# A retention in 64-row groups, and a start that prepares only the first slot

## The chip, the cores and the metric

One Trainium2 chip, one of its cores. The metric is the time of one execution on the device, in microseconds. The kernel is written engine by engine: each engine runs its own list of instructions in order, and semaphores hold them together. The names are: TensorE (PE in the rows, PEld for its weight loads), VectorE (DVE), ScalarE (ACT), GpSimd (POOL) and SyncE (SP), which issues DMAs.

## What is computed

Eight sequences of 512 tokens with 256 features, all in float32. The first half is a retention with 16 heads of 16 features; queries come from the normalised `x`, keys and values both from `ctx`. The second half is a chain of three feed-forward blocks with 4-bit weights and LoRA parts.

```python
q = _xpos(split(layernorm(x)), downscale=False)
k = _xpos(split(ctx), downscale=True)
v = split(ctx)
scores = jnp.einsum('bhsd,bhtd->bhst', q, k) * D[None]    # D[n, m] = gamma_h ** (n - m), n >= m
out = jnp.einsum('bhst,bhtd->bhsd', scores, v)
x = x + jnp.tanh(g_xattn[0]) * out

h = layernorm(x)
for blk in range(3):                                       # w = (q / 7.5 - 1) * scale, plus LoRA
    y = gelu(layernorm(linear(h, 2 * blk)))
    h = linear(y, 2 * blk + 1) + h
x = x + jnp.tanh(g_ffn[0]) * h
```

## The kernel before

The eight sequences run as four pairs (`p`); the two sequences of a pair are its slots (`s`). A slot has four tiles of 128 tokens (`t`), and a unit `u = 4 s + t` is one tile of one slot, so a pair has eight units. A tile has two chunks of 64 tokens (`c`, `NC = 2`), and the 256 features make two halves of 128 (`f`, `NF = 2`), eight heads each.

**Queries and keys** are rotated with tables (`tab`) that hold the decay too, so that the retention needs only a causal mask inside a chunk and a running state from chunk to chunk. GpSimd makes the keys (`prepare_k`, L238 and L242, two instructions a tile) and, for pairs 1 to 3, the queries (`prepare_q`, L251 and L255). For pair 0 VectorE makes the queries (`prepare_first_q`, L525 and L535). TensorE turns both to features on the partitions (`transpose_qk`, L712), ScalarE copies them to `qT` and `kT` (`evacuate_qk`, L385 and L386), and SyncE spreads the queries by DMA into `q_wide`, in which each head has its own columns and zeros elsewhere (L193). `v_chunk` holds the values twice wide with zeros, once for each chunk (`spread_values`, L366).

**Retention**, for each unit and each half `f` (index `i = 2 u + f`): scores, two matmuls with all 128 feature rows and 512 moving columns, each to 64 partitions (L728); VectorE masks them into `sT` (L571); 8 matmuls with the values, tokens in the columns (L762), copied by ScalarE to `intra` (L358); the state update, 8 matmuls (L746), masked by VectorE to block diagonals (L583). At the end of a unit `to_tokens` puts together what comes from the state (L781) and from `intra` through the constant `pick` (L785), with tokens on the partitions. VectorE adds it to `x` with the row's gate (`residual_x1`, L592) and takes statistics (L543). GpSimd makes inverse deviations (`inverse_std`, L270 to L276), ScalarE normalises (L343), and TensorE transposes to `hT` (L792).

**Feed-forward**, per block and slot, alternating between the slots: linear 1 (L827, L828, L836), statistics, scaling (L350), transposes (L854), gelu twice (L376), the rest of its rounding (L604), linear 2 (L867, L873), the residual (L611). Beside it the next pair is prepared. GpSimd's list of a pair runs: inverse deviations of slot 0; keys of tiles 0 to 2 of the next pair's slot 0; inverse deviation of slot 1, first half; key tile 3; inverse deviation of slot 1, second half; then the blocks. The next pair's `x` and `ctx` are loaded by SyncE once `x1` of the same slot is complete (`x1_ready`, L199).

**Start.** Everything stands ahead of pair 0: both slots' queries and keys with their transposes, the biases (`bias_part`, L302), the weights: integers to floats on ScalarE (L467), times scale on VectorE (L680), plus the LoRA product of TensorE (L943), added on VectorE (L686, L689), then split into two rounded parts (`w2_hi` on ScalarE L479, `w2_lo` on GpSimd L324) or centred (L483). TensorE waits for all weights (L958) before the first scores.

## Time and profile before

| | us |
|---|---|
| median of three runs | 401.7 (400.59 to 402.12) |
| the profiled execution | 402.06, span of its instructions 400.0 |
| TensorE busy | 352.8 (88%), weight loads 250.3 (63%) |
| VectorE, ScalarE, GpSimd busy | 287.3, 204.4, 217.1 |
| start to the first scores | 45.69 |

The page's own lines of busy tenths, in 40 slices of 10 us each, show the four pairs by the rhythm of the other engines:

```profile
PE   0344499989999999989999999889999999999984
DVE  2799777689864877788856777789666777556655
POOL 7699901777778311878778114678777012223320
```

The chain that ended last is for 68% on TensorE:

```profile
PE 68%; DVE 16%; ACT 6%; DMA 3%; issue 3%; POOL 2%; SPq 0%; DVEq 0%; POOLq 0%; ACTq 0%
```

A busy share is an average over stages: a stretch in which TensorE leaves no gap and one in which it waits stand side by side, so the stages are read one by one below. In rows of the timeline a number in brackets at the end is the engine's idle time before the row, with what ended it.

### The profile page before, as it was taken

How to read it: one execution, taken by the hardware profiler on the slowest of the kernel's cores; microseconds unless marked ns; L12 is line 12 of the kernel's file. 1: busy time of each engine (PE TensorE's matmuls, PEld its weight loads, DVE VectorE, ACT ScalarE, POOL GpSimd, SP SyncE). 2: the span in 40 equal slices, each digit the busy share in tenths (PEclk: the TensorE clock that was granted, in tenths of full speed). 3: DMA queues.
4: the chain of work that ended last, by engine and by line, in shares of the span. 5: the costliest groups of instructions: out<-in, count | busy, mean ns of one | idle time of the engine just before them, and what ended most of it. 6: DMA issues, size and time to landing. Idle time of an engine off the chain costs nothing.

```text
span 400.0 us, 10117 instructions
## 1 busy us (share of the span) xinstructions
PE 352.8 (88%) x4152; PEld 250.3 (63%) x4152; DVE 287.3 (72%) x690; ACT 204.4 (51%) x397; POOL 217.1 (54%) x286
## 2 busy tenths in 40 slices
PE   0344499989999999989999999889999999999984
PEld 0222155668888555768887555678887455788772
DVE  2799777689864877788856777789666777556655
ACT  4446612366777503356767313367777203566561
POOL 7699901777778311878778114678777012223320
PEclk9999999999999999999999999999999999999999
DMA  8964212030030243030030423110020600000003
GB/s 258 374 154 85 32 24 87 27 106 2 0 54 0 32 131 109 2 106 0 2 54 0 89 75 108 38 69 2 6 47 2 157 5 4 2 0 2 1 2 105
DMA packets 17372, 23.51 MB, mean 59 GB/s; under 512 B 1837, under 2 KB 14253, under 8 KB 16942
## 3 DMA queue, kind: packets, MB, share of 16 engines
q1 hardware_dynamic: 16592, 22.03, 20.2%
q10 hardware_dynamic: 734, 0.83, 0.8%
q8 instruction: 33, 0.54, 0.6%
q14 instruction: 13, 0.11, 0.1%
HBM read 14.46 MB, written 4.19 MB: 47 GB/s over the span
## 4 chain that ended last, share of the span: by engine, by line
PE 68%; DVE 16%; ACT 6%; DMA 3%; issue 3%; POOL 2%; SPq 0%; DVEq 0%; POOLq 0%; ACTq 0%
PE bank L728 15%; PE bank L828 8%; PE bank L867 7%; PE bank L836 7%; PE bank L762 6%; PE bank L854 5%; PE bank L781 4%; PE bank L873 4%; PE bank L785 3%; DMA tab<-in_tables 3%; DVE u_lo L604 3%; ACT u_hi L376 3%; PE bank L827 3%; PE bank L792 2%; PE bank L746 2%
## 5 line engine op out<-in xcount | busy, mean ns | idle before, releaser
L270 POOL TENSOR_TENSOR ve<-mv,eps 128x2 f32<-128x2 f32 x64 | 15.9, 249 | 141.4 <-DVE mv L549 141.1
L728 PE MATMUL bank<-q_wide,kT 128*64 128x512 f32 x256 | 70.1, 622 | 7.7 <-DVE w L686 7.7
L543 DVE BATCH_NORM_STATS2 st<-bank 128x6 f32<-128x256 f32 x96 | 36.4, 420 | 28.0 <-PE bank L836 28.0
L828 PE MATMUL bank<-w,h 128*128 128x256 f32 x192 | 56.3, 380 | 0.0
L571 DVE TENSOR_TENSOR shared<-bank,const 128x512 f32<-128x512 f32 x64 | 44.1, 690 | 16.1 <-PE bank L728 15.8
L272 POOL TENSOR_TENSOR rs<-ve,minus_half 128x2 f32<-128x2 f32 x64 | 52.7, 823 | 5.0
L350 ACT ACTIVATE zn<-bank,rs 128x256 f32<-128x256 f32 x96 | 40.1, 470 | 29.5 <-POOL rs L272 29.5
L358 ACT ACTIVATE u_exact<-bank 128x256 f32<-128x256 f32 x32 | 12.3, 384 | 83.3 <-PE bank L762 83.3
L836 PE MATMUL bank<-w,h 128*128 128x256 f32 x192 | 53.9, 379 | 0.0
L238 POOL TENSOR_TENSOR k_prod<-ctx,tab 128x512 f32<-128x512 f32 x32 | 41.6, 1301 | 14.9 <-DMA ctx<-in_ctx 14.8
L762 PEld LDWEIGHTS bank<-shared,v_chunk 128*32 128x32 f32 x1024 | 17.4, 110 | 51.5 <-DVE shared L571 27.3
L376 ACT ACTIVATE u_hi<-bank,vec 128x512 fp32r<-128x512 f32 x48 | 34.7, 773 | 22.8 <-PE bank L854 22.8
L611 DVE SCALAR_TENSOR_TENSOR h<-bank,vec,h 128x512 f32<-128x512 f32 x48 | 33.8, 745 | 12.5 <-PE bank L873 12.5
L867 PE MATMUL bank<-u_hi,w_hi 128*128 128x512 f32 x96 | 42.0, 438 | 0.7 <-ACT u_hi L376 0.7
L604 DVE TENSOR_TENSOR u_lo<-u_exact,u_hi 128x512 fp32r<-128x512 f32 x48 | 32.3, 697 | 13.5 <-ACT u_exact L376 13.5
L867 PE MATMUL bank<-u_hi,w_lo 128*128 128x512 f32 x96 | 37.9, 395 | 0.0
L836 PEld LDWEIGHTS bank<-w,h 128*128 128x128 f32 x192 | 34.9, 190 | 3.9
L712 PE MATMUL bank<-const,qr 128*128 128x128 f32 x64 | 14.4, 312 | 25.5 <-POOL kr L242 16.5
L376 ACT ACTIVATE u_exact<-bank,vec 128x512 f32<-128x512 f32 x48 | 34.7, 780 | 0.0
L828 PEld LDWEIGHTS bank<-w,h 128*128 128x128 f32 x192 | 29.1, 192 | 8.6
L854 PE MATMUL bank<-const,zn 128*128 128x128 f32 x192 | 29.1, 274 | 1.9 <-ACT zn L350 1.9
L251 POOL TENSOR_TENSOR q_prod<-qr,tab 128x512 f32<-128x512 f32 x24 | 30.6, 1276 | 0.0
(81 smaller groups left out, 696.4 us busy)
## 6 DMA issues: line engine op xcount, KB each, us to landing
x<-in_x SPq DMA_DIRECT2D x8, 512.0 KB, 3.6
ctx<-in_ctx SPq DMA_DIRECT2D x8, 512.0 KB, 4.7
q_wide<-qT SPq DMA_DIRECT2D x64, 64.0 KB, 2.4
out<-zn SPq DMA_DIRECT2D x8, 512.0 KB, 4.5
tab<-in_tables SPq DMA_DIRECT2D x2, 1024.0 KB, 11.1
shared<-in_scales SPq DMA_DIRECT2D x2, 768.0 KB
x<-in_qweights SPq DMA_DIRECT2D x1, 1024.0 KB, 14.7
zn<-in_qweights SPq DMA_DIRECT2D x1, 512.0 KB, 14.0
```

The lines of the kernel that those rows point to most:

```text
L238: pool.tensor_tensor(k_prod[:, t % 2], ctx[:, s, t, :].unsqueeze(1).broadcast_to([P, 2, D]), tab[:, t, 2:4, :], ALU.mult).then_inc(k_mul, 1)
L272: pool.tensor_tensor(rs[:, s, d], ve[:, s, d], minus_half[:, 0:2], ALU.pow).then_inc(ln_rs, 1)
L350: act.activation(zn[:, s, 2 * d + i, :], bank[2 * s + d][:, i * D:(i + 1) * D], ACT.Identity, scale=rs[:, s, d, i:i + 1]).then_inc(zn_read ...
L376: act.activation(dst[:, f, :], bank[4 + 2 * s + f][:, :], ACT.Gelu, bias=vec[:, 1, blk, f:f + 1], scale=vec[:, 0, blk, f:f + 1]).then_inc( ...
L571: dve.tensor_tensor(sT[:, i % 2], bank[i % 2][:, :].rearrange("p (h n) -> p h n", h=HH), causal.unsqueeze(1).broadcast_to([P, HH, C]), ALU ...
L604: dve.tensor_tensor(u_lo[:, f], u_exact[:, f], u_hi[:, f].bitcast(F32), ALU.subtract).then_inc(u_lo_ready[f], 1)
L728: last = pe.matmul(bank[i % 2][c * C:(c + 1) * C, :], kT[:, s, f, cols], q_wide[:, s, f, :, cols], start=True, stop=True)
L762: last = pe.matmul(bank[2 + u % 2][32 * j:32 * (j + 1), g * C:(g + 1) * C], v_chunk[:, s, t, head].rearrange("p c e -> p (c e)"), sT[:, i ...
L828: pe.matmul(out, hT[s][:, 0, t * P:(t + 1) * P], w1[:, blk, 0, :], start=False, stop=False, skip_group_check=True)
L836: last = pe.matmul(out, hT[s][:, 1, t * P:(t + 1) * P], w1[:, blk, 1, :], start=False, stop=True, skip_group_check=True)
L854: last = pe.transpose(bank[4 + 2 * s + f][:, t * P:(t + 1) * P], zn[:, s, t, f * P:(f + 1) * P], ident)
L867: pe.matmul(bank[2 * s + f][:, :], w[:, blk, k, f * P:(f + 1) * P], u_hi[:, k, :], start=(i == 0), stop=False)
```

## The change

**Retention.** A unit is now worked as a whole. Scores take 64 feature rows at a time (`GROUPS = 2`): the queries of even and odd heads stand in `q_two`, the keys in `k_head` as two masked copies, and each matmul has 64 rows, 128 columns out and 128 moving. The two row groups write to two banks. The values come with two heads side by side in `v_pair`; the state is made straight from `kr` and `ctx` in 64 by 64 blocks and every chunk's state keeps its own place. The output has the features on the partitions, ScalarE copies it (`outT`), and two transposes bring it to tokens. The order within a unit is written out anew on TensorE and VectorE.

**Start.** Only slot 0 of pair 0 is prepared ahead. Slot 1's queries, the biases and the weights stand beside the retention of pair 0 (`prepare_beside_first` on ScalarE and VectorE, `transpose_qk(0, T + u, bank[7])` and `lora_product` on TensorE). The product with the scales moves from VectorE to GpSimd. The integers have a buffer of their own (`q_int`). GpSimd's `w2_less_high` stands in pair 0 behind the inverse deviations of slot 0 and ahead of the keys.

```diff
             def spread_queries(p, s):
-                sp.wait_ge(t_ev, 2 * UNITS * p + 2 * T * (s + 1))
-                for h in range(HH):
-                    rows = slice(h * HD, (h + 1) * HD)
-                    sp.dma_start(q_wide[rows, s, :, h, :], qT[rows, s]).then_inc(wide_in[s], 16)
+                for half in range(2):
+                    cols = slice(half * S // 2, (half + 1) * S // 2)
+                    sp.wait_ge(t_ev, 3 * (UNITS * p + T * s + T // 2 * (half + 1)))
+                    for r in range(P // PAIR_W):
+                        rows = slice(r * PAIR_W, (r + 1) * PAIR_W)
+                        sp.dma_start(q_two[rows, s, :, r % 2, cols], qT[rows, s, :, cols]).then_inc(two_in[half][s], 16)
...
             load_x(0, 0)
-            load_tables(0)
+            load_table(0)
             load_ctx(0, 0)
-            load_tables(1)
+            for t in range(1, T):
+                load_table(t)
             load_x(0, 1)
             load_ctx(0, 1)
-            sp.dma_start(q_int, q_d[:, 0:8, :]).then_inc(q_in, 16)
-            sp.dma_start(q_int2, q_d[:, 8:12, :]).then_inc(zn_moved, 16)
+            sp.dma_start(q_int[:, :, :], q_d).then_inc(q_in, 16)
...
             def pair(p, more):                                 # GpSimd
                 for d in range(2):
                     inverse_std(p, ln_event(0, 0, d))
+                for b in range(BLOCKS) if p == 0 else []:
+                    w2_less_high(b)
                 for t in range(T - 1) if more else []:
                     prepare_k(p + 1, 0, t)
...
-            pool.memset(q_wide[:, 0].rearrange("p f h s -> p (f h s)"), 0.0).then_inc(wide_zero, 1)
+            pool.memset(q_two[:, :, :, :, :].rearrange("p s f j n -> p (s f j n)"), 0.0).then_inc(two_zero, 1)
...
+            for l in range(LAYERS):
+                pool.wait_ge(w_deq, l + 1)
+                for k in range(NF):
+                    pool.tensor_tensor(weight(l)[:, k], weight(l)[:, k], w_scale[:, k, l * D:(l + 1) * D],
+                                       ALU.mult).then_inc(w_scaled, 1)
...
             def pair(p, more):                                 # ScalarE
                 for u in range(UNITS):
-                    evacuate_intra(p, u)
+                    if u == UNITS - 1:
+                        if p == 0:
+                            for b in range(BLOCKS):
+                                split_w2(b)
+                                centre_w1(b)
+                        evacuate_h(p, 0, 0)
+                    evacuate_out(p, u)
+                    if p == 0:
+                        prepare_beside_first(u)
...
                 act.activation(qT[:, s, :, cols], halves[:, 0:NF], ACT.Copy).then_inc(t_ev, 1)
-                act.activation(kT[:, s, :, cols], halves[:, NF:2 * NF], ACT.Copy).then_inc(t_ev, 1)
+                keys = halves[:, NF:2 * NF].rearrange("p f (c n) -> p f c n", c=NC)
+                for a in range(2):
+                    act.activation(k_head[:, s, :, NC * t:NC * (t + 1), a, :], keys, ACT.Identity,
+                                   scale=const[:, C_HEAD + a:C_HEAD + a + 1]).then_inc(t_ev, 1)
...
             def pair(p, more):                                 # VectorE
+                for r in range(GROUPS):
+                    evacuate_scores(p, 0, r)
+                for u in range(UNITS):
+                    s, t = u // T, u % T
+                    evacuate_state(p, s, NC * t)
+                    if u + 1 < UNITS:
+                        evacuate_scores(p, u + 1, 0)
+                    if t < T - 1:
+                        evacuate_state(p, s, NC * t + 1)
+                    if u + 1 < UNITS:
+                        evacuate_scores(p, u + 1, 1)
+                    if u >= 1:
+                        residual_x1(p, u - 1)
+                        x1_statistics(p, u - 1)
+                    if p == 0:
+                        prepare_beside_first(u)
...
+            def prepare_beside_first(u):                       # VectorE
+                if u < T:
+                    if u % 2 == 0:
+                        x_statistics(0, 1, u)
+                    prepare_first_q(1, u, 1)
+                if u == 1:
+                    centre_bias()
+                for l in range(2 * (u - T), 2 * (u - T) + 2) if T <= u < T + LAYERS // 2 else []:
+                    add_lora(l)
...
-                for c in range(NC):
-                    cols = slice(t * P + c * C, t * P + (c + 1) * C)
-                    last = pe.matmul(bank[i % 2][c * C:(c + 1) * C, :], kT[:, s, f, cols], q_wide[:, s, f, :, cols],
-                                     start=True, stop=True)
+                for f in range(NF):
+                    for c in range(NC):
+                        chunk = NC * t + c
+                        for r in range(GROUPS):
+                            rows = slice(GROUP_W * r, GROUP_W * (r + 1))
+                            col = (NC * f + c) * 2 * C
+                            last = pe.matmul(score_bank(u, r)[:, col:col + 2 * C],
+                                             k_head[rows, s, f, chunk].rearrange("p a n -> p (a n)"),
+                                             q_two[rows, s, f, :, chunk * C:(chunk + 1) * C], start=True, stop=True,
+                                             skip_group_check=True)
...
+                if s == 0 and k == 0:                          # update_state
+                    pe.wait_ge(t_ev, 3 * (UNITS * (p + 1) if p >= 1 else T))
+                    if p >= 1:
+                        pe.wait_ge(o_ev, 2 * SLOTS * p)
...
+                        last = pe.matmul(bank[4 + u % 2][rows, f * P + c * C:f * P + (c + 1) * C], state[rows, s, chunk, f, :],
+                                         qT[rows, s, f, chunk * C:(chunk + 1) * C], start=(c == 0 and f == 0), stop=(c == 1),
+                                         skip_group_check=True)
...
             def pair(p, more):                                 # TensorE
+                scores(p, 0)
+                for u in range(UNITS):
+                    s, t = u // T, u % T
+                    update_state(p, s, NC * t)
+                    if u + 1 < UNITS:
+                        scores(p, u + 1)
+                    out_from_state(p, u, 0)
+                    if t < T - 1:
+                        update_state(p, s, NC * t + 1)
+                    out_from_scores(p, u)
+                    out_from_state(p, u, 1)
+                    if u == UNITS - 1:
+                        h_half_to_features(p, 0)
+                    if u >= 1:
+                        to_tokens(p, u - 1)
+                    if p == 0 and u < T:
+                        pe.wait_ge(t_ev, 3 * (T + u))
+                        transpose_qk(0, T + u, bank[7])
+                    for l in range(2 * (u - T), 2 * (u - T) + 2) if p == 0 and T <= u < T + LAYERS // 2 else []:
+                        lora_product(l)
+                h_half_to_features(p, 1)
                 to_tokens(p, UNITS - 1)
...
             def lora_product(l):
+                if l == 0:
+                    pe.wait_ge(lora_in, 32)
+                    pe.wait_ge(t_ev, 3 * UNITS)
+                else:
+                    pe.wait_ge(w_ready, 2 * l)
```

## Rows read from the trace of the kernel before

**Rows 1.** Busy time by stretch, all engines; us and busy time (instructions), clock, DMA.
```profile
45.69:49.30 3.61, 3.61 (x9) 0.76 (x9) 0.84 (x2) 3.61 (x9) 2.92 (x3) 1.00 0.45 69
...
85.14:135.14 50.00, 48.98 (x277) 40.09 (x277) 36.42 (x88) 37.48 (x75) 39.28 (x50) 1.00 0.09 19
135.14:172.63 37.49, 36.36 (x757) 21.22 (x757) 28.49 (x72) 10.79 (x23) 13.09 (x22) 1.00 0.33 91
...
310.76:342.89 32.13, 32.12 (x737) 18.13 (x737) 23.84 (x55) 8.62 (x18) 3.27 (x9) 1.00 0.21 52
```

**Rows 2.** TensorE in order of time, pair 0: start, us, engine, line, operation.
```profile
58.85 0.43 PE L762 MATMUL bank<-shared,v_chunk 128*32 128x64 f32 x16
59.10 0.31 PE L746 MATMUL bank<-v_chunk,kr 128*32 128x32 f32 x16
59.34 1.08 PE L728 MATMUL bank<-q_wide,kT 128*64 128x512 f32 x4
60.34 0.43 PE L762 MATMUL bank<-shared,v_chunk 128*32 128x64 f32 x16
...
60.83 0.66 PE L781 MATMUL bank<-shared,qT 128*64 128x128 f32 x8
...
62.74 0.43 PE L762 MATMUL bank<-shared,v_chunk 128*32 128x64 f32 x16
```

**Rows 3.** VectorE in order of time, retention of pair 1.
```profile
146.96 0.69 DVE L571 TENSOR_TENSOR shared<-bank,const 128x512 f32<-128x512 f32 x1
147.57 0.41 DVE L583 TENSOR_TENSOR shared<-bank,const 128x256 f32<-128x256 f32 x1
...
149.51 0.48 DVE L592 SCALAR_TENSOR_TENSOR x<-bank,row_gate,x 128x256 f32<-128x256 f32 x1 [0.52 <-PE bank L785]
150.03 0.43 DVE L543 BATCH_NORM_STATS2 st<-x 128x6 f32<-128x256 f32 x1
```

**Rows 4.** VectorE, GpSimd and TensorE in order of time, pair 1; last row pair 0.
```profile
153.28 0.48 DVE L592 SCALAR_TENSOR_TENSOR x<-bank,row_gate,x 128x256 f32<-128x256 f32 x1 [0.51 <-PE bank L785]
...
159.21 1.28 POOL L238 TENSOR_TENSOR k_prod<-ctx,tab 128x512 f32<-128x512 f32 x1 [3.31 <-DMA ctx<-in_ctx]
...
165.34 0.20 POOL L270 TENSOR_TENSOR ve<-mv,eps 128x2 f32<-128x2 f32 x1
...
170.13 0.20 POOL L270 TENSOR_TENSOR ve<-mv,eps 128x2 f32<-128x2 f32 x1 [1.43 <-DVE mv L549]
...
172.63 1.09 PE L792 MATMUL bank<-const,zn 128*128 128x128 f32 x8 [1.04 <-ACT zn L343]
...
85.14 1.09 PE L792 MATMUL bank<-const,zn 128*128 128x128 f32 x8 [1.28 <-ACT zn L343]
```

**Rows 5.** TensorE in order of time: LoRA products, first scores of two pairs.
```profile
18.62 2.10 PE L943 MATMUL bank<-shared 32*128 32x256 f32 x12
...
45.69 3.68 PE L728 MATMUL bank<-q_wide,kT 128*64 128x512 f32 x8 [7.69 <-DVE w L686]
...
135.14 1.94 PE L728 MATMUL bank<-q_wide,kT 128*64 128x512 f32 x8
```

**Rows 6.** All engines in order of time, the start.
```profile
6.53 1.08 DVE L661 BATCH_NORM_STATS2 bias_st<-zn 65x6 f32<-65x256 f32 x3 [5.27 <-DMA zn<-in_bias]
...
12.41 0.75 DVE L535 TENSOR_TENSOR qr<-q_prod 128x256 f32<-128x256 f32 x2
...
19.44 2.96 DVE L525 SCALAR_TENSOR_TENSOR q_prod<-x,minus_mean,tab 128x512 f32<-128x512 f32 x2
...
25.68 0.66 PE L712 MATMUL bank<-const,qr 128*128 128x128 f32 x2 [0.32 <-issue]
...
34.22 1.41 DVE L525 SCALAR_TENSOR_TENSOR q_prod<-x,minus_mean,tab 128x512 f32<-128x512 f32 x2
...
41.69 0.41 DVE L689 SCALAR_TENSOR_TENSOR w<-bank,w 128x256 f32<-128x256 f32 x1
...
46.38 3.74 POOL L324 TENSOR_TENSOR w_lo<-w,w_hi 128x512 fp32r<-128x512 f32 x3 [0.71 <-ACT w_hi L479]
```

More of the change, by code:

```diff
@@ new lines, in out_from_scores @@
+                for f in range(NF):
+                    for c in range(NC):
+                        for j in range(2):
+                            for r in range(GROUPS):
+                                pair_of_heads = 2 * r + j
+                                col = ((NC * f + c) * 2 + j) * C
+                                dst = f * P + c * C
+                                pe.matmul(bank[4 + u % 2][PAIR_W * pair_of_heads:PAIR_W * (pair_of_heads + 1), dst:dst + C],
+                                          v_pair[:, s, NC * t + c, P // PAIR_W * f + pair_of_heads].rearrange("p a e -> p (a e)"),
+                                          sT[:, u % 2, r, col:col + C],
+                                          start=(t == 0 and f == 0 and c == 0), stop=(t == 0 and c == 0), skip_group_check=True)
@@ L787, in to_tokens @@
+            def to_tokens(p, u):
+                pe.wait_ge(out_ev, UNITS * p + u + 1)
+                for f in range(NF):
+                    last = pe.transpose(bank[4 + u % 2][:, (NF + f) * P:(NF + f + 1) * P], outT[:, u % 2, f, :], ident)
                 last.then_inc(tok_ps, 1)
```

390 lines of the change are left out of this document (177 added, 213 removed).

## The prediction, made before the result was known

> **What bounds the kernel now.** I read four views in this order: busy time by stretch, TensorE in order of time inside a retention, the other engines' rows beside it, and what ended TensorE's idle time. The stretches [rows 1] show a start of 45.69 us before the first scores. Each of the first three pairs then has a retention with its first linear layer (37.49 us in pair 1, up to the transposes of slot 1) and a feed-forward stretch (50.00 us, TensorE 48.98 busy, which the change leaves alone); the last pair's retention takes 32.13 us. TensorE leaves no idle time there.
>
> A unit is 128 tokens of one slot. Between the same matmul of one unit and the next lie 62.74 - 58.85 = 3.89 us [rows 2]: scores 1.0 twice, product of scores and values 0.25 twice, state 0.24 twice, then 62.74 - 60.83 = 1.91 for what L781 and L785 do and the second scores, so about 0.95 for the former (all differences of starts). VectorE spends per unit two score evictions at 0.61 from start to start, two state evictions at 0.41, the residual 0.51 and the statistics 0.47 [rows 3], with 0.4 more for aggregates in every second unit: about 3.2 us with waits, so it is close behind.
>
> A third bound can't be seen in the busy shares. Pair 1's next context is asked for once x1 of slot 0 is complete (153.28 + 0.48 = 153.76). GpSimd starts its keys at 159.21, is through three tiles at 165.34, does the first inverse deviation of slot 1, a fourth tile, and then waits 1.43 us for VectorE's statistics at 170.13; the transposes follow at 172.63, after 1.04 us of idle TensorE [rows 4]. So this chain lasts 172.63 - 153.76 = 18.87 us and can't be shorter than 18.87 - 1.43 = 17.44, however fast the second half of a retention is.
>
> **Steady retention after the change.** Scores: 8 matmuls per unit of 64 rows, 128 columns out and 128 moving, in place of four with 512 moving. Today two of them run beside each other, to two halves of the partitions, and a pair holds TensorE 60.34 - 59.34 = 1.0 [rows 2]. The new ones are a quarter as long each; if the two row groups run beside each other, four such pairs need 4 x 0.22 = 0.88, plus start: 1.0 in place of 2.0. If they don't, 1.9. The trace has one case of row groups: three LoRA products with 32 rows each, two matmuls of 256 each, in 2.10 us in the start [rows 5]. That is as long as one product alone would be at the slow pace shown there (below), so the groups did overlap; I take 1.0. The state update keeps 8 instructions where there were 16 and 64 columns instead of 32 (0.24), the product of scores and values keeps its 16 matmuls (0.5), the two products with the state take 0.24 each (half the moving columns of L781, a bit more than a quarter of 0.95 each), and two transposes replace L785: 0.22, two of the eight that take 1.09 at 85.14 [rows 4]. Sum 1.0 + 0.48 + 0.5 + 0.48 + 0.22 = 2.7, with 0.3 for more changes of tile form: 3.0. VectorE's state eviction falls from 256 to 128 columns, 0.41 to about 0.28, an estimate by its columns. The loop between both (tokens land 0.2, residual 0.51, statistics 0.47 or 0.83, state 0.3, TensorE's state, products and transposes 1.3) gives 2.8 to 3.2. I take 3.15 per unit, 0.74 less than 3.89; bounds 2.9 and 3.6.
>
> **Pairs 1 and 2.** Scores wait for three copies per tile on ScalarE in place of two, 0.55 later at the end of the stage, which TensorE's own transposes of h cover (0 to 0.5). The state update now also waits for the output of slot 1, behind it in TensorE's queue stand scores(1) and all that follows; VectorE's evictions stand behind the same output today, so it costs 0 to 0.3. Following the fill, x1 of slot 0 is complete 17.0 us after the first scores, against 153.76 - 135.14 = 18.62 now: -1.6. From there the GpSimd chain holds: -1.43 at most, and TensorE stands idle about 4 us in front of the slot 1 transposes. Together -3.0 a pair, -6.0 for two (bounds -1.5 and -4 each).
>
> **Pair 3** prepares nothing. Units 0 to 6 give 7 x 0.74, the tail 0.6: -5.8 (bounds -2 and -8).
>
> **The start.** The two q_wide clears become one of a quarter of the elements in all, VectorE takes over the clear of v_pair before x has landed, the bias work leaves, the tables come in four parts. But VectorE's queries of tiles 2 and 3 (the product alone 2.96 us for two tiles beside GpSimd's keys, against 1.41 at 34.22) still end near 25, and their transposes follow at 25.68 [rows 6]. The four query copies of the first half stand in SP's queue behind the weight and scale loads; I let them land by then (0 to 3 us later). Scores start at S = 26.5 in place of 45.69: -19.2 at this point.
>
> **Pair 0, where it is given back.** TensorE's unit u < 4 ends with transposes of slot 1's tile u and waits for its query, which VectorE makes at the end of its own unit u. So both run in turn: transposes 0.44 (four of the eight in 1.09 [rows 4]), state 0.24, scores 1.0, landing 0.2, then on VectorE two evictions and a state 1.5, wait for tokens 0.4, residual and statistics 1.0, query 1.1 (half of 1.41 and of 0.75 [rows 6]): 5.9 a unit. Unit 0 has a fill of 4.4, x statistics 1.5 and the query 1.2: 7.1. The next three: 17.7, plus x statistics 1.6, an aggregate 0.4, a query beside GpSimd's scaling 0.9, and the rest of the bias work (1.08 for its first part [rows 6], about 2.2 in all, nearly all of it hidden beside TensorE's 1.9): 20.9. In units 4 to 6 each LoRA product waits for the addition before it (0.85 and 0.2 on TensorE, 0.8 or 0.68 on VectorE, from 0.41 for half a layer [rows 6]): 7.0, 5.7 and 6.1. The last weight is ready at W = S + 46 (a little is saved by the shorter token step). Then, all in program order: ScalarE's split 0.7 and GpSimd's subtraction 1.25 [rows 6], three key tiles 6.13, an inverse deviation with a fourth tile 3.36 (170.13 - 1.43 - 165.34), and 2.5 from the last inverse deviation to the transposes [rows 4]: 13.9. GpSimd does its three subtractions and four tiles ahead of slot 1's deviations, so TensorE, done with linear 1 near S + 53, waits some 7 us. Slot 1's transposes begin at 26.5 + 46 + 13.9 = 86.4, now 85.14 [rows 4]: +1.3, so the 19.2 are gone already.
>
> Beside this stands the clock. The same eight score matmuls took 3.68 us at 45.69, after 7.69 us of idleness, and 1.94 at 135.14 [rows 5]: the lengths are those of 1.2 and of 2.4 GHz, though the granted clock reads 1.00 in the stretch [rows 1]. The new kernel begins its scores after the same thin work: +2.4 for the fill at the slow level, and in units 0 to 6 the turns could stay slow. All of it slow would add 7 in units 1 to 3 and 9 in units 4 to 6. I take +3 in all (0 to +18). Pair 0: +4.3 (bounds -4 and +18).
>
> The Trainium skill ("TensorE: Matmul & The Clock Gate", Why this matters for your kernels) advises against gaps of more than about 3 us between bursts, as the clock falls back; this trace agrees for 7.69 us of idleness. By that rule the 4 to 7 us gaps ahead of slot 1's transposes would cost up to what rows 5 show for one restart.
>
> **Sum**, against the profiled execution (402.06, span 400.0): 4.3 - 6.0 - 5.8 = -7.5, so a span of 392.5 and 394.6 us timed. The median of the runs is 0.36 below the profiled one; I forecast 394.5.
>
> **Rivals.**
> A. The turns in pair 0 are slow, at 1.2 GHz throughout: +18 in place of +3 gives 409; it decides against the change from about +10 (402) on. For it: every transpose and product of today's start is at the slow pace. Against: at that pace TensorE would be busy for some 6 of 8 us a unit, and today's scores are at the fast pace once TensorE works without a break (1.08 for four at 59.34 [rows 2]).
> B. Writes of two row groups to one PSUM bank. The two products with the state go to both halves of one bank's partitions from two row groups. If they run one after the other, each adds 0.21, 0.43 a unit: a period of 3.6, +1.8 in pairs 1 and 2, +3 in pair 3, +2 in pair 0, so 403. The Trainium skill ("TensorEngine Tiling (Array Packing)", Gotcha 1: PSUM Pressure) says that different row tiles cannot use the same bank at the same time. No row here shows two row groups on one bank.
> C. The row groups of the scores don't overlap: 0.9 more a unit, +7 in pair 3 and pair 0, +4 in pairs 1 and 2: 416. The LoRA row speaks against it.
> D. The turns and the key chain cost less than reckoned (GpSimd idle sooner, VectorE's work filling TensorE's turns): pair 0 at -4, the others at their good bounds: 380 to 388.
>
> **How the numbers follow.** Forecast case (388 to 400) 0.48, A 0.17, B 0.12, C 0.06, D 0.17. A measurement of this kernel tells 0.5% (2 us) from no change. Faster by over 0.5% (below 399.7): the forecast case nearly whole, D, a third of B: 0.67. Within: 0.11. Slower: A, C and half of B: 0.22. The range reaches from D's middle to A's end: 383 to 409.
>
> **What the profile would show.** Right: scores starting at 26 to 29; in pair 0 a unit of 5.5 to 7 us with TensorE waiting for VectorE's query or addition; slot 1's transposes of pair 0 not before 84, with TensorE idle for several us ahead of them and GpSimd's keys unbroken before; about 4 us of the same idleness in pairs 1 and 2, none in pair 3; 3.0 to 3.3 us a unit in pair 3 and 26 to 27 us from its scores to linear 1. Wrong: score matmuls whose eight starts span 1.7 us (C), gaps between the state products (B), GpSimd idle before slot 1's deviations in pairs 1 and 2 (the chain does not bind, and the gain is larger), or pair 0's transposes before 80.

## The result, and the profile after

The changed kernel takes 431.97 us (median of four runs, 429.68 to 436.05) against 401.44 us: 1.077 times as long, 95% interval 1.067 to 1.087. The forecast of 394.5 had the other sign, and its range ended at 409. The profiled execution (434.24 us) has a span of 432.4 us, 39.9 over the 392.5 of the prediction's sum. Times here are medians of all executions of a kernel, and ratios leave out those that lie over 1.5% above its fastest one (one each of e2 and e12, two of e11).

From the page of the changed kernel: TensorE's busy tenths and its granted clock, in 40 equal slices of 10.8 us.

```profile
PE   0215666998779998998799989987999899999994
PEclk9999656556769999999999999999999999999999
```

In the kernel before the clock row is 9 throughout. Now slices 5 to 12 (43 to 130 us, pair 0) read 5 to 7. By stretch, changed kernel (window, its length in us, then busy time and instructions of TensorE, weight load, VectorE, ScalarE, GpSimd; clock, DMA share, GB/s):

```profile
0.00:37.63 37.63, 4.11 (x17) 3.00 (x17) 15.10 (x22) 8.33 (x18) 22.08 (x26) 1.00 0.78 229
37.63:86.61 48.98, 35.82 (x425) 27.87 (x425) 25.27 (x69) 15.11 (x31) 15.27 (x21) 0.64 0.12 33
86.61:112.00 25.39, 23.29 (x249) 17.86 (x248) 10.81 (x32) 9.56 (x20) 6.65 (x8) 0.57 0.01 2
174.72:209.63 34.91, 31.60 (x653) 25.63 (x653) 26.77 (x72) 11.38 (x25) 13.20 (x24) 1.00 0.34 104
209.63:260.75 51.12, 49.02 (x277) 40.11 (x277) 36.86 (x88) 39.78 (x84) 39.07 (x49) 1.00 0.06 14
346.88:375.28 28.40, 27.53 (x633) 22.61 (x634) 21.49 (x56) 8.41 (x19) 3.27 (x9) 1.00 0.18 54
```

The last three answer to [rows 1]: pair 1's retention fell from 37.49 to 34.91, its feed-forward rose from 50.00 to 51.12, pair 3's retention fell from 32.13 to 28.40. So the new retention is the faster one. The loss lies in pair 0: from 86.61 to 112.00 us TensorE was busy for 23.29 of 25.39 us and ran at 0.57 of full speed.

Changed kernel, TensorE in order of time, start and pair 0 (start, us, line, operation, idle time before it and what ended it):

```profile
37.63 2.08 PE L788 MATMUL bank<-q_two,k_head 64*128 64x128 f32 x16 [14.09 <-DMA q_two<-qT]
45.92 0.66 PE L766 MATMUL bank<-const,qr 128*128 128x128 f32 x2 [2.60 <-issue]
...
65.69 0.66 PE L766 MATMUL bank<-const,qr 128*128 128x128 f32 x2 [4.30 <-issue]
...
95.54 2.07 PE L1022 MATMUL bank<-shared 32*128 32x256 f32 x4 [0.94 <-DVE w L725]
98.16 2.08 PE L788 MATMUL bank<-q_two,k_head 64*128 64x128 f32 x16
...
121.53 1.97 PE L860 MATMUL bank<-const,zn 128*128 128x128 f32 x8 [4.65 <-ACT zn L364]
```

The scores of a unit (listed x16) take 2.08 us in seven of pair 0's eight units and 1.16 in pairs 1 to 3, and a LoRA product takes 2.07 where the fast level gives 1.12. The first scores stood 14.09 us for their query copies. SyncE's own rows and VectorE's last weight, changed kernel:

```profile
6.23 1.32 SPq L227 DMA_DIRECT2D q_int<-in_qweights  x1
7.60 5.06 SPq L231 DMA_DIRECT2D shared<-in_scales  x2
18.36 9.14 SPq L205 DMA_DIRECT2D q_two<-qT  x8
```

```profile
106.96 0.69 DVE L721 TENSOR_TENSOR w<-bank,w 128x512 f32<-128x512 f32 x1 [1.30 <-PE bank L1022]
```

With these the 39.9 us divide without a rest. S is the start of pair 0's first scores and W the end of the last weight; the forecast's +3 for the clock is counted in S to W:

| step | forecast | measured | difference |
|---|---|---|---|
| S | 26.5 | 37.63 | +11.1 |
| S to W | 46 + 3 | 107.65 - 37.63 = 70.0 | +21.0 |
| W to slot 1's transposes | 13.9 | 121.53 - 107.65 = 13.9 | 0.0 |
| feed-forward of pair 0 | 50.0 | 174.72 - 121.53 = 53.2 | +3.2 |
| retentions of pairs 1 and 2 | -3.0, -3.0 | -2.6, -3.1 | +0.3 |
| feed-forwards of pairs 1 and 2 | 0 | +1.1, +1.1 | +2.2 |
| pair 3 | -5.8 | -3.7 | +2.1 |

### The profile page after: what moved, and what is told of

Read it like the earlier page. It is cut to its first block, busy times and chain, and to the rows that moved or that the text cites. A ratio compares the mean times of both kernels' runs of the same rounds, so it can differ in the third digit from the quotient of the medians.

```text
span 432.4 us, 9283 instructions
## 1 busy us (share of the span) xinstructions
PE 358.3 (83%) x3736; PEld 287.5 (66%) x3736; DVE 274.1 (63%) x681; ACT 217.7 (50%) x444; POOL 213.3 (49%) x297
## 4 chain that ended last, share of the span: by engine, by line
PE 44%; ACT 15%; POOL 15%; DVE 10%; DMA 8%; issue 5%; SPq 1%; POOLq 0%; DVEq 0%; ACTq 0%
PE bank L788 8%; POOL k_prod L250 6%; PE bank L934 4%; DMA ctx<-in_ctx 4%; PE bank L809 4%; DMA q_two<-qT 4%; PE bank L844 4%; PE bank L825 4%; POOL rs L284 4%; POOL kr L254 3%; PE bank L895 3%; ACT zn L371 3%; ACT k_head L413 3%; PE bank L903 3%; DVE u_lo L643 3%
## 5 line engine op out<-in xcount | busy, mean ns | idle before, releaser
L616 DVE TENSOR_TENSOR sT<-bank,const 128x512 f32<-128x512 f32 x64 | 43.2, 685 | 34.6 <-PE bank L788 34.6
L895 PE MATMUL bank<-w,h 128*128 128x256 f32 x192 | 57.5, 387 | 0.0
L788 PE MATMUL bank<-q_two,k_head 64*128 64x128 f32 x512 | 44.1, 321 | 15.3 <-DMA q_two<-qT 14.1
L903 PE MATMUL bank<-w,h 128*128 128x256 f32 x192 | 53.9, 379 | 0.0
L788 PEld LDWEIGHTS bank<-q_two,k_head 64*128 64x128 f32 x512 | 37.4, 220 | 18.6 <-DMA q_two<-qT 14.5
L250 POOL TENSOR_TENSOR k_prod<-ctx,tab 128x512 f32<-128x512 f32 x32 | 40.9, 1279 | 12.9 <-DMA ctx<-in_ctx 12.9
L401 ACT ACTIVATE u_hi<-bank,vec 128x512 fp32r<-128x512 f32 x48 | 35.1, 790 | 19.2 <-PE bank L921 19.2
L643 DVE TENSOR_TENSOR u_lo<-u_exact,u_hi 128x512 fp32r<-128x512 f32 x48 | 32.7, 693 | 17.8 <-ACT u_exact L401 17.6
L809 PE MATMUL bank<-ctx,kr 64*64 64x64 f32 x448 | 31.9, 251 | 0.6 <-DVE state L623 0.6
## 6 DMA issues: line engine op xcount, KB each, us to landing
q_int<-in_qweights SPq DMA_DIRECT2D x1, 1536.0 KB, 16.4
```

Of the source, the lines that this page charges most:

```text
L250: pool.tensor_tensor(k_prod[:, t % 2], ctx[:, s, t, :].unsqueeze(1).broadcast_to([P, 2, D]), tab[:, t, 2:4, :], ALU.mult).then_inc(k_mul, 1)
L401: act.activation(dst[:, f, :], bank[4 + 2 * s + f][:, :], ACT.Gelu, bias=vec[:, 1, blk, f:f + 1], scale=vec[:, 0, blk, f:f + 1]).then_inc( ...
L616: dve.tensor_tensor(sT[:, u % 2, r].rearrange("p (g n) -> p g n", n=C), score_bank(u, r)[:, :].rearrange("p (g n) -> p g n", n=C), causal. ...
L643: dve.tensor_tensor(u_lo[:, f], u_exact[:, f], u_hi[:, f].bitcast(F32), ALU.subtract).then_inc(u_lo_ready[f], 1)
L788: last = pe.matmul(score_bank(u, r)[:, col:col + 2 * C], k_head[rows, s, f, chunk].rearrange("p a n -> p (a n)"), q_two[rows, s, f, :, chu ...
L809: last = pe.matmul(state_bank[GROUP_W * g:GROUP_W * (g + 1), f * GROUP_W:(f + 1) * GROUP_W], kr[keys, s, t, col:col + GROUP_W], ctx[keys, ...
```

## The experiments

All are edits of the changed kernel. Ratios are to the kernel before, run on the same chip. S is the start of pair 0's first scores, T that of slot 1's transposes in pair 0. A turn is what each of pair 0's units 0 to 3 ends with: TensorE waits for a query tile of slot 1 that VectorE makes, and transposes it.

| kernel | us | ratio, 95% interval | S | S to T |
|---|---|---|---|---|
| before | 401.4 | | 45.7 | 39.5 |
| changed | 432.0 | 1.077 (1.067 to 1.087) | 37.6 | 83.9 |
| e1 weights after copies | 417.8 | 1.040 (1.036 to 1.044) | 23.5 | 81.9 |
| e4 slot 1's queries ahead | 416.3 | 1.037 (1.033 to 1.041) | 38.2 | 65.5 |
| e3 whole start ahead | 397.1 | 0.990 (0.986 to 0.993) | 46.9 | 39.2 |
| e2 filler | 423.5 | 1.051 (1.042 to 1.059) | 38.1 | 72.4 |
| e6 more filler | 435.4 | 1.085 (1.081 to 1.089) | 37.6 | 83.2 |
| e5 e1 and more filler | 426.6 | 1.062 (1.057 to 1.067) | 29.2 | 84.1 |
| e10 e1 and less filler | 414.3 | 1.032 (1.027 to 1.037) | 24.8 | 77.9 |
| e11 e5 with thin filler | 446.6 | 1.104 (1.097 to 1.111) | 29.0 | 106.1 |
| e7 e3, keys later | 396.3 | 0.988 (0.985 to 0.991) | 47.0 | 37.4 |
| e8 e7, weights sooner | 397.5 | 0.991 (0.988 to 0.994) | 46.6 | 39.4 |
| e9 e8, scales on ScalarE's queue | 407.1 | 1.015 (1.013 to 1.017) | 54.8 | 37.2 |
| e12 e7 and filler | 397.8 | 0.993 (0.988 to 0.997) | 46.8 | 37.2 |

**e1: the loads behind the copies.**

```diff
+sp.wait_ge(two_zero, 1)
+spread_queries(0, 0)
 sp.dma_start(q_int[:, :, :], q_d).then_inc(q_in, 16)
 for k in range(NF):
     sp.dma_start(w_scale[:, k, :], ...)
-sp.wait_ge(two_zero, 1)
-for s in range(SLOTS):
-    spread_queries(0, s)
+spread_queries(0, 1)
```

> Only SyncE's order changes: the weight integers and scales are asked for behind slot 0's query copies instead of ahead of them. Theory 1 (the first scores, at 37.6 us, wait for the query copies because these stand behind the weight loads in the queue): first scores at 23 to 26 us, and about 12 us off the whole, 419 to 422 us, since everything behind them in pair 0 keeps its length. Rival (something else paces pair 0, the weights above all, which now land later): first scores early, but slot 1's transposes of pair 0 stay near 121 us and the time stays at 430 to 432.

Measured 417.75 us, 14.2 less, a little below the expected 419. TensorE in order of time, e1:

```profile
23.50 2.08 PE L788 MATMUL bank<-q_two,k_head 64*128 64x128 f32 x16
26.13 1.67 PE L788 MATMUL bank<-q_two,k_head 64*128 64x128 f32 x16
31.74 0.66 PE L766 MATMUL bank<-const,qr 128*128 128x128 f32 x2 [2.60 <-issue]
```

The wait for the copies is gone and the whole of it reaches the end: S to T falls by 2.0 only, although the weights are now asked for 21 us later. The second row also shows the level rising within one unit, after which a wait of 2.60 us follows and the next scores are at 2.08 again (33.38).

**e4 and e3: how much of the preparation stands ahead.** e4 makes slot 1's queries, their transposes and its values ahead of pair 0; the biases and weights stay beside it. e3 puts these ahead too, with the LoRA products in banks 0 to 5. What is left of the change in e3 is the new retention and the small parts of the new start: GpSimd's product with the scales, the tables in four loads, the buffer of the integers.

```diff
 # e4, VectorE; the same move on ScalarE and TensorE
-for t in range(0, T, 2):
-    x_statistics(0, 0, t)
-    prepare_first_q(0, t)
+for s in range(SLOTS):
+    for t in range(0, T, 2):
+        x_statistics(0, s, t)
+        prepare_first_q(s, t)
 # e3, in addition, TensorE
+for l in range(LAYERS):
+    lora_product(l)
+pe.wait_ge(w_ready, 2 * LAYERS)
 for p in range(PAIRS - 1):
```

> One part of the start is undone: slot 1's queries, keys, transposes and values of pair 0 are prepared ahead of the first scores; biases and weights stay beside the retention. Theory 1 and 2 together: VectorE has 14 us of nothing to do ahead of the first scores, so these stay near 38 us; units 0 to 3 lose their turns, 37.7 us become 16 to 24, and the total is 412 to 420 us. Rival (only the LoRA turns of units 4 to 6 and the clock matter): over 427 us.

> The new retention alone: slot 1, the biases and the weights of pair 0 are prepared ahead of the first scores, as in the kernel before, each LoRA product in a bank of its own. Theory (the start is what costs; the retention itself gains 2.6, 3.1 and 3.7 us in pairs 1 to 3 and as much in pair 0, less 1.1 a feed-forward stretch): first scores at 46 to 52 us, 391 to 398 us in all. Rival (the retention form is itself the loss, for instance by its low clock): above 405 us.

Measured 416.34 and 397.12 us, both within the range of their theory. S to T falls from 83.9 to 65.5 to 39.2: slot 1's queries beside the retention cost 18.4 us, the weights and biases another 26.3, and both together save only 46.9 - 37.6 = 9.3 of start. With e1's order of loads the start saves 46.9 - 23.5 = 23.4, and still pair 0 costs 81.9 - 39.2 = 42.7 more: e1 is 20.6 us slower than e3. e3 itself, the new retention with a start of 46.9 (before 45.7), is faster than the kernel before by 1.0%.

**e2, e6: full-array filler in the waits of pair 0.** It takes nothing away and adds work, in matmuls whose result nobody reads: 24 ahead of the first scores, 5 ahead of each of slot 1's four query transposes, 2 ahead of the third and the fifth LoRA product (e6: 24, 10, and 6 ahead of all but the first).

```diff
+def fill(n):
+    for _ in range(n):
+        pe.matmul(bank[7][:, 0:256], ident, const[:, 0:256], start=True, stop=True)
 ...
 pe.wait_ge(t_ev, 3 * (T + u))
+fill(5)
 transpose_qk(0, T + u, bank[7])
```

> TensorE gets work that nobody reads, on all 128 rows and columns, where it waits in pair 0: 24 products with the identity (256 columns, f32) ahead of the first scores, 5 ahead of each of slot 1's query transposes, 2 ahead of every second LoRA product. Theory 2 (pair 0 is long because TensorE runs at 1.2 GHz there): eight-pair score groups fall from 2.08 to 1.16 us and the stretch from the first scores to the last LoRA addition from 70 to 48 to 54 us, so 412 to 418 us in all. Rival (the turns between VectorE and TensorE are long by their waits, not by the clock): the filler costs its own time and the total stays at 430 or grows to 440.

> The changed kernel, its loads in the order in which it has them, with e2's filler made longer in the turns where the slow level came back: 24 ahead of the first scores as in e2, 10 (was 5) ahead of each query transpose of slot 1, 6 ahead of each of the six LoRA products (was 2 ahead of three). First scores stay at 38.1. Theory (the level follows from the waits and the thin products): the level stays fast through pair 0, slot 1's transposes 60 to 66 us behind the first scores (e2 72.4, the changed kernel 83.9), total 411 to 417. Rival (the filler only occupies TensorE): more filler is more time, 68 matmuls more at 0.22 to 0.43 us, those that stand on the chain give 425 to 435.

e2, TensorE in order of time:

```profile
25.01 13.20 PE L966 MATMUL bank<-const 128*128 128x256 f32 x48 [1.49 <-ACT k_head L413]
38.14 1.16 PE L788 MATMUL bank<-q_two,k_head 64*128 64x128 f32 x16
...
59.38 0.44 PE L766 MATMUL bank<-const,qr 128*128 128x128 f32 x2 [2.10 <-DVE qr L579]
...
60.34 1.54 PE L788 MATMUL bank<-q_two,k_head 64*128 64x128 f32 x16
...
73.72 1.22 PE L1029 MATMUL bank<-shared 32*128 32x256 f32 x4 [1.16 <-DVE w L725]
75.48 2.08 PE L788 MATMUL bank<-q_two,k_head 64*128 64x128 f32 x16
```

e2 is 8.5 us faster than the changed kernel with more work in it: 423.45. Added work alone doesn't shorten a kernel; the rival, in which the waits and not the clock make the turns long, had 430 and more. The scores are at 1.16 in five of the first six units, and the transposes of its turns begin at S + 6.6, 12.9, 21.2 and 29.5, where the changed kernel has 8.3, 17.1, 28.1 and 37.7. The level fell after a wait of 2.10 us (59.38) and again among the LoRA products, after one of 1.16; the last two units have their scores at 2.08. For that the total is above the expected 412 to 418, and S to W is 58.6 in place of 48 to 54.

e6 then held the level in all eight units, and its total of 435.4 is that of the rival (425 to 435), 18 us above the theory. The filler had been sized wrongly: each is listed as two matmuls and takes 0.44 us at the fast level, not 0.22. The 70 behind S are some 31 us of TensorE's time, against about 15 us of waits. What the fast level gives is here paid again in filler.

**e5, e10: both causes at once.** e1's order of loads with filler: e5 4 ahead of the scores, 10 a turn, 6 for a LoRA product; e10 0, 5 and 3 (in both only the last five of the six LoRA products have it).

> The changed kernel with both suspected causes taken away: SyncE asks for the int4 weights and the scales behind slot 0's query copies, and TensorE fills its waits in pair 0 with full-array matmuls into bank 7 that nobody reads (4 ahead of the first scores, 10 ahead of each of the four query transposes of slot 1, 6 ahead of each of the six LoRA products: 80 of them, 0.22 us each at the fast level, 0.43 at the slow). Theory (the copies behind the loads, and the clock in pair 0, are the whole of the miss): first scores at 24.5 (e1 23.5, plus a filler of 1), scores x16 at 1.16 in nearly all eight units, slot 1's transposes 62 to 68 us behind the first scores instead of 81.9, total 398 to 404. Rival (what pair 0 lacks is engine time on VectorE, ScalarE and GpSimd; the slow pace only follows from it): transposes 78 to 84 us behind the first scores, total 413 to 420. If the slow level comes back in the LoRA units as in e2: between them, 404 to 413.

> e5 with less filler: none ahead of the first scores, 5 (was 10) ahead of each of the four query transposes, 3 (was 6) ahead of each LoRA product. A filler matmul of e5 took 0.44 us (it is two passes, listed x2), twice what I had set down, so e5's 74 behind the first scores were 31 us of TensorE's time; the waits that they covered are 2.3 to 4.3 and 0.9 to 1.2 us. Theory (pair 0 at the fast level needs no more than before's engines give it, the rest of e5 was filler): first scores at 23.5, S to slot 1's transposes 84.05 - 20*0.44 - 18*0.44 = 67, if the level holds, total 401 to 406. If the slow level comes back between: 72 (as e2), total 406 to 411. Rival (pair 0 stays long at the fast level for another reason): 76 or more, total over 413.

Both totals lie above the theory's range, 426.64 also above the rival's (413 to 420), and 414.32 with S to T at 77.9 where the rival had been put (over 413, 76 or more). e5's 70 fillers behind S are again some 31 us, so its total decides nothing. What e5 gives is a LoRA unit at the fast level, with every piece visible. TensorE in order of time, e5:

```profile
66.86 1.12 PE L1029 MATMUL bank<-shared 32*128 32x256 f32 x4
69.15 4.51 PE L966 MATMUL bank<-const 128*128 128x256 f32 x12 [1.17 <-DVE w L725]
73.58 1.13 PE L1029 MATMUL bank<-shared 32*128 32x256 f32 x4
...
77.96 2.76 PE L966 MATMUL bank<-const 128*128 128x256 f32 x12
80.64 1.13 PE L1029 MATMUL bank<-shared 32*128 32x256 f32 x4
```

From one unit's first product to the next: 80.64 - 66.86 = 13.78, less 4.51 and 2.76 of filler: 6.5; the unit after gives 92.56 - 80.64 - 2.86 - 2.75 = 6.3. The prediction had 7.0, 5.7 and 6.1 for such units. The changed kernel takes 92.53 - 81.59 = 10.9 for one. Both are lower ends, as filler also gives VectorE and ScalarE time to get ahead. In e10 the level came and went (the first scores and those at 49.09 and 67.14 are at 2.08), and a unit's filler was longer than the waits it covered, so it doesn't test the rival cleanly either. In part the rival is right: what is estimated further below for the fast level, 50 us from S to W and 13.9 from there, is still far above e3's 39.2. So filler shows, by e2, that the level is one of the causes, and it is a poor cure.

**e11: the same filler, a quarter of the array.** `bank[7][0:64, 0:256], ident[0:64, 0:64], const[0:64, 0:256]` in e5's fill.

> e5 with the same 84 fillers on a quarter of the array (64 rows by 64 columns of weights, 256 columns of data). It tells apart what holds TensorE's level in pair 0. Theory (a quarter-filled product doesn't hold it up, as the 64-row retention of the changed kernel didn't at 0.62 of full speed while it was busy for 54.76 of 70.02 us): scores x16 at 2.08 in most of the eight units, fillers 0.87 each, pair 0 longer than in e5 by 30 to 50 us, total 455 to 480. Rival (only waits let it fall; any work without a gap holds it): as e5, scores at 1.16 and a total of 424 to 430.

446.57 us, between the range of the theory and that of the rival. First TensorE in order of time, e11, then its busy time by stretch, and the same 20 us of e5.

```profile
77.81 2.08 PE L788 MATMUL bank<-q_two,k_head 64*128 64x128 f32 x16
83.11 5.38 PE L966 MATMUL bank<-const 64*64 64x256 f32 x12
91.43 5.38 PE L966 MATMUL bank<-const 64*64 64x256 f32 x12 [0.94 <-DVE w L725]
```

```profile
40.00:60.00 20.00, 20.00 (x280) 14.15 (x281) 13.34 (x40) 11.19 (x24) 5.30 (x8) 1.00 0.20 54
60.00:80.00 20.00, 18.84 (x148) 12.02 (x148) 8.47 (x21) 3.07 (x6) 10.54 (x15) 0.76 0.22 67
80.00:100.00 20.00, 19.06 (x104) 10.96 (x104) 4.25 (x12) 2.46 (x5) 0.00 (x0) 0.50 0.00 1
```

```profile
80.00:100.00 20.00, 18.12 (x194) 13.67 (x192) 6.74 (x22) 5.60 (x12) 2.54 (x2) 1.00 0.00 1
```

Neither theory holds whole. Without a wait thin work kept the fast level for 20 us (units 2 to 4 at 1.16), as it does in pairs 1 to 3. After the first wait among the LoRA products (1.17 us, up to 70.16) it fell, and from 71.0 to 90.4 us the granted clock is 0.50 with TensorE busy all the time, so no second wait held it down. In e5 the level fell after the same wait too: the filler behind it takes 4.51 us, the next one 2.76. But there it was back before that filler ended, and two later waits of 0.94 us behind full-array work left it at 1.00 (73.7 to 99 us). So both count: a wait lets the level go, and with this thin work behind it the level doesn't come back soon.

**e7, e8, e9: what binds e3.** All three start from e3. e7 moves GpSimd's third key tile of the next pair between the two inverse deviations of slot 1, where the fourth stood, and the fourth into the feed-forward; e8 also converts the weights earlier on ScalarE; e9 also has the scales asked for by ScalarE's queue, behind its tanh.

```diff
 # e7, GpSimd
-for t in range(T - 1) if more else []:
+for t in range(T - 2) if more else []:
     prepare_k(p + 1, 0, t)
 for d in range(2):
     inverse_std(p, ln_event(0, 1, d))
     if more and d == 0:
-        prepare_k(p + 1, 0, T - 1)
+        prepare_k(p + 1, 0, T - 2)
 ...
     inverse_std(p, ln_event(blk + 1, s, 1))
+    if more and (blk, s) == (0, 0):
+        prepare_k(p + 1, 0, T - 1)
```

> e3 (new retention, everything prepared ahead of pair 0) with one thing changed: GpSimd does the third of the next pair's four key tiles behind the inverse deviations of slot 1's first half (it did three ahead of them) and the fourth behind those of the first linear layer's first products, so that slot 1's gate to the h transposes stands behind 2 to 3 key tiles of 2.05 us instead of 4. Theory (the key chain sets slot 1's transposes in pairs 0 to 2, where TensorE waits 1.2 to 1.8 us ahead of them): the waits go, 1.2 to 1.8 us in each of three pairs, total 392 to 394. Rival (the fourth key tile then delays GpSimd's inverse deviations inside the feed-forward by as much as it gave): 396 to 399.

> e7 with ScalarE's six conversions of the int4 weights put ahead of the last two evacuations of the prologue, where it waits 3.3 and 3.7 us for TensorE; in e3 they began at 36.97, GpSimd then waited 3.64 us for the first, scaled until 46.07, and the first scores came at 46.91. Theory (the prologue is a chain through GpSimd's twelve scalings of 0.69 us): first scores 3 to 3.6 us sooner, at 43.5, total 3 to 3.6 us below e7, 388.5 to 391. Rival (slot 0's copies or the biases are last then): 0 to 1.5 us below e7.

> e8 with the two loads of scales asked for by ScalarE (at about 12 us, behind its tanh) in place of SyncE. In e8 the weights were converted at 34.05, but GpSimd stood 3.71 us until 37.49 before it scaled, released by no engine in the trace; what is left is the scales' transfer, behind the 1.5 MB of int4 weights on SyncE's queue. Theory (the queue order sets the start): GpSimd scales from 33.8 (the end of its gate rows), first scores at 42.9 instead of 46.56, total 3 to 4 us below e8, 393.5 to 395. Rival (the DMA engines, not the order, are full until 37): first scores within 0.7 of e8's, total 397 to 398; slot 0's inputs, with which the scales then compete, could also put it back by 1 to 2.

e7: 396.31 us, 0.8 below e3, within the scatter of both. Both sides of its rival are in the trace: pair 2's retention fell from 34.88 to 33.43 us and its feed-forward rose from 51.12 to 52.48; TensorE's waits of 1.8 ahead of slot 1's transposes became 1.0 and 0.4. The key chain binds, but what is moved is only paid elsewhere. e8 brought nothing (397.54, first scores 46.56 in place of 46.96): GpSimd began its scalings at 37.49, in e7 at 37.86, although the integers were converted at 34.05. e9 asked for the scales sooner and lost 9.6 us. GpSimd in order of time, e8 and then e9:

```profile
37.49 8.23 POOL L342 TENSOR_TENSOR w<-w,shared 128x256 f32<-128x256 f32 x12 [3.71 <-issue]
```

```profile
36.28 1.26 POOL L245 TENSOR_TENSOR k_prod<-ctx,tab 128x512 f32<-128x512 f32 x1 [13.70 <-DMA ctx<-in_ctx]
```

Slot 1's context came 13.70 us late, so the first scores stood at 54.79. That the scales' transfer holds e8's start is inferred from this; e9 couldn't show the gain. Its six runs spread from 402.1 to 407.9 us, and the profiled one is at the low end. The Trainium skill ("DMA: Bandwidth & Descriptors", Issuing engines are not separate DMA queues) says that transfers asked for by different engines run on the same 16 DMA engines and interleave. e9 agrees: on another queue the scales were a rival of SyncE's loads, where on SyncE's own they stood behind them; the integers took 33.1 us to land in place of 16.3, and the context ahead of them came late.

**e12: filler in e7's wait ahead of the first scores.** Ten full-array matmuls once the last evacuation is done.

> e7 with ten full-array matmuls into bank 7, which nobody reads, in the 7.20 us that TensorE stands ahead of the first scores (39.76 to 46.96). In e7 the first two units run at the slow level after that wait (scores x16 2.08, unit starts 46.96, 49.59, 53.83, 58.10), in pair 1 the same units at the fast one (135.94, 137.41, 140.34, 143.75). Theory (the wait lets the level fall, full-array work in it brings it back, at no cost while it ends before 46.96): the first three units take 7.8 us instead of 11.1, total 392 to 394, 3.3 us below e7. Rival (the filler outlasts the wait or the level doesn't rise): total 396 to 400.

397.80 us, no gain over e7's 396.31. TensorE in order of time, e12:

```profile
38.60 4.58 PE L1032 MATMUL bank<-const 128*128 128x256 f32 x20
46.82 1.19 PE L791 MATMUL bank<-q_two,k_head 64*128 64x128 f32 x16 [3.63 <-DVE w L724]
48.55 2.08 PE L791 MATMUL bank<-q_two,k_head 64*128 64x128 f32 x16
```

The filler was at the fast level and ended 3.63 us too soon. Unit 0's scores still came at 1.19, unit 1's at 2.08 (e7 has 2.08 in both): the fall arrived after the wait, in the work behind it.

## Why the prediction was wrong

**What bounds the kernel.** Right. VectorE's period and the key chain are where they were put: from x1 of slot 0 (its last residual ends at 192.51) to slot 1's transposes in pair 1 the changed kernel takes 17.12 us, forecast 17.44.

**A unit.** Within its bounds, with each part put too short. Changed kernel, TensorE in order of time, pair 3:

```profile
351.28 1.16 PE L788 MATMUL bank<-q_two,k_head 64*128 64x128 f32 x16
...
354.69 1.16 PE L788 MATMUL bank<-q_two,k_head 64*128 64x128 f32 x16
...
358.11 1.16 PE L788 MATMUL bank<-q_two,k_head 64*128 64x128 f32 x16
359.20 0.45 PE L844 MATMUL bank<-qT,state 64*64 64x64 f32 x8
359.57 0.65 PE L825 MATMUL bank<-sT,v_pair 128*32 128x64 f32 x32
360.16 0.45 PE L844 MATMUL bank<-qT,state 64*64 64x64 f32 x8
360.54 0.44 PE L854 MATMUL bank<-const,u_exact 128*128 128x128 f32 x2
360.91 0.45 PE L809 MATMUL bank<-ctx,kr 64*64 64x64 f32 x8
361.29 1.16 PE L788 MATMUL bank<-q_two,k_head 64*128 64x128 f32 x16
```

The stretch from 358.11 to 361.29 closes a slot and has one state update in place of two; it takes 3.18. Those with all parts take 3.41 and 3.42 (351.28 to 354.69 to 358.11), and the mean from 351.28 to 367.96 is 3.34, where 3.15 had been forecast. Scores take 1.09 from start to start (forecast 1.0), each state product 0.38 (0.24), the product with the values 0.59 (0.5), the transposes 0.37 (0.22), each state update 0.38 (0.24). That is 3.57 for 2.7; 0.14 come back where a product and an update run through each other, and the 0.3 added for changes of tile form covered only part of the rest.

Rival C (no overlap of the row groups) is out: the eight score matmuls of a unit take 1.09, not the 1.7 that C gives. Rival B is not settled. A state product's 0.38 lies between the forecast's 0.24 and B's 0.45, and a unit's 3.41 between 3.15 and 3.6. The state updates, whose matmuls come from one row group, take 0.38 as well, which speaks against the shared bank as the reason, but no run gave the products a bank each.

**Pairs 1 and 2.** Right in the retentions: -2.6 and -3.1 for -3.0. TensorE idles 1.78 ahead of the transposes and not 4. x1 of slot 0 was complete 17.8 us behind the first scores, not 17.0, and TensorE's own units were longer; the key chain sets the end all the same. The feed-forwards, which were to stay, grew by 1.1 each. Two of TensorE's waits in pair 1's, changed kernel (waiter, releaser, us in total, times, longest):

```profile
PE bank L921 <- ACT zn L371: 1.2, 1, 1.2
PE bank L788 <- ACT k_head L413: 0.4, 1, 0.4
```

The first was 0.4 in the kernel before; the spread of the values ahead of that scaling takes 1.28 in place of 1.06. The second is the third copy per tile on ScalarE, for which 0 to 0.5 had been allowed. No run here undid either alone.

**Pair 3.** Mis-sized by 2.1. The starts of unit 0's and unit 7's scores lie 21.08 us apart, before 26.29: -5.2, the 7 x 0.74 of the forecast. That it fits so well is partly luck: 0.59 of it are four transposes of slot 0's normalised tokens, which the kernel before did ahead of unit 7's scores (334.01) and the changed kernel does in the tail (373.17). The tail from there to linear 1 went from 5.84 to 7.32, where 0.6 less was taken. The old kernel's unit 7 also has its scores in two halves, the second at 338.49, 1.44 us after the first, so the two tails don't begin at the same point of a unit.

**The first step that failed: "I let them land by then (0 to 3 us later)".** The four query copies did stand in SyncE's queue behind the weight and scale loads, as the prediction itself said, and S came 11.1 us late, not 0 to 3. Their wait is longer than that, 14.09 us: slot 0's last transposes were through at 23.5, about 3 us sooner than reckoned, so 3 of the 14 don't show in S. The kernel before asks for its first copies only at 27.55 us, so no row priced copies right behind the loads, and the upper end should then have been the loads' whole transfer: 1.5 MB of integers and twice 768 KB of scales, of which the integers alone took 16.4 us to land in the changed kernel. e1 moved the copies alone and had 14.2 us back.

**The second: "I take +3 in all (0 to +18)".** The mechanism was rival A, with 0.17 of the chance. The turns themselves were right. With the fast level in most of them e2 begins them at S + 6.6, 12.9, 21.2 and 29.5 (the last one part slow). The forecast has 7.1 and 13.0 for the first two and 28.0 for the last. e5's LoRA units are 6.5 and 6.3 once their filler is taken off. The changed kernel's fourth turn is at 37.7 and its LoRA units take 10.9. With e2's 29.5 and e5's way from its fourth turn to the last weight (99.36 - 63.15 = 36.2, less 15.7 of filler, 20.5) S to W would be 50 at the fast level, measured 70.0. So the level costs about 20, an estimate pieced together from two kernels and rather an upper end, of which 3 were taken; rival A's own term (7 + 9 + 2.4) had the right size. Some 4 us are the turns' own. No run has pair 0 at the fast level throughout without filler, so what is shown is that the level costs much (e2); how much is estimated.

A's evidence was weighed wrongly. Against it stood that today's scores are fast once TensorE works without a break; but the turns are breaks. They wait 2.60, 2.27, 4.30 and 3.04 us for a query and 0.94 to 1.16 for a weight, and this was in the forecast's own reckoning of the turns. It also counted that TensorE would be busy for 6 of 8 us at the slow pace; it was busy for 35.82 of 48.98 and for 23.29 of 25.39 us, and the granted clock was 0.64 and 0.57 all the same. The rule of the Trainium skill ("TensorE: Matmul & The Clock Gate", Why this matters for your kernels) against gaps over about 3 us had been applied to the wait ahead of slot 1's transposes alone. e12's 3.63 us agree with it. The measurement goes beyond the rule where the level fell after shorter waits: 2.60 us in e1, 2.10 and 1.16 in e2.

**The wait ahead of slot 1's transposes.** The 13.9 us from the last weight came out at 13.88, TensorE idle for 4.65 of them and not 7: it was done with linear 1 at 116.88, 9.2 us behind the last weight and not 7. But the feed-forward behind it was taken as untouched: its first transposes take 1.97 us for 1.09, and it lost 53.2 - 51.1 = 2.1 to the restart.

**The sum.** -7.5 was made of gains of 19.2 and 11.8 and losses of 23.5 in pair 0. The gain of the start depended on a queue and the loss in pair 0 on the clock, and both were priced near their good ends. With A's +18 and the copies' 11.1 the same sum reads 394.5 + 15 + 11.1 = 420.6; what is still missing are rows 4 to 7 of the table (7.8) and 6 of S to W.

## What to carry to other kernels

Work moved from a prologue into a loop is not hidden merely because TensorE has idle time there. Here 9 us of start were bought with 45 us of pair 0: each piece made TensorE wait for another engine, and the waits took the fast level from the work around them, about 20 of the 45 by the estimate above. When such waits appear in your own reckoning, price the whole stretch at the slow level and make that the forecast, not the rival. And when copies stand behind loads in a queue, ask first what must land before them: moving them ahead of the loads gave 14 us.

## What was unexpected of the hardware

- The level went with what was done, not with being busy alone: 0.50 with TensorE busy for 19.06 of 20 us of thin products (e11), 1.00 with full-array filler in the same places and TensorE busy for 18.12 of 20 (e5), and 1.00 with thin work that had no wait in it (e11, 40 to 60 us).
- The clock column reads 1.00 over the first scores of the changed kernel, e1, e3 and e5, while these take 2.08 us. Only from the durations can it be seen that the level is the slow one.
- The fall shows late: after a wait of 3.63 us the next scores were still at 1.19, those 1.73 us later at 2.08 (e12).
- Two row groups that write to the two halves of one bank's partitions (the state products, listed x8) took 0.38 us, as long as the state updates, which come from one row group. Whether the two groups run beside each other is not shown.
